# Two indirect calls of GpSimd in a row before a wait, with new orders of turns and a second queue for the last pass

**Trace summary.** How to read it: one execution, slowest core, us unless ns; L and a number is a source line. 1 busy time by engine, 2 the same in 40 slices (tenths; PEclk the granted TensorE clock), 3 DMA queues, 4 the chain that set the end, 5 groups by cost and what they waited for, 6 DMA issues and landing times.

```text
span 794.9 us, 13288 instructions
## 1 busy us (share of the span) xinstructions
PE 620.6 (78%) x4180; PEld 523.5 (66%) x4180; DVE 388.5 (49%) x1056; ACT 343.6 (43%) x667; POOL 388.9 (49%) x400
## 2 busy tenths in 40 slices
PE   2489759988697977869789859689778889977780
PEld 2389657678566967768678758357644558876770
DVE  6543116876868744532224034667777855400102
ACT  2346437734366534536544435213222224645340
POOL 1545655664465545555545555622204454455552
PEclk9989988999699999989988989989869989989795
DMA  9541113111311213221321131100301001212213
GB/s 340 185 172 38 31 44 84 37 35 58 84 34 33 65 31 94 64 38 44 90 62 40 37 90 38 33 17 14 88 9 28 17 27 34 61 40 75 66 41 109
DMA packets 45122, 50.22 MB, mean 63 GB/s; under 512 B 14456, under 2 KB 36344, under 8 KB 45056
## 3 DMA queue, kind: packets, MB, share of 16 engines
q0 software_dynamic: 11776, 24.14, 12.2%
q1 hardware_dynamic: 33280, 25.23, 10.0%
HBM read 32.04 MB, written 17.29 MB: 62 GB/s over the span
## 4 chain that ended last, share of the span: by engine, by line
PE 37%; DMA 25%; issue 20%; POOL 8%; DVE 7%; ACT 3%; POOLq 0%; ACTq 0%; DVEq 0%; SPq 0%
DMA xs<-tokens_in,idx_in 15%; PE bank L615 10%; DMA tokens_out<-ys,idx_out 9%; PE bank L595 9%; PE bank L602 4%; POOL xs L1088 4%; PE pair L735 3%; POOL tokens_out L1100 3%; PE pair L703 2%; PE pair L539 2%; PE bank L576 2%; PE pair L519 1%; PE pair L529 1%; ACT ys L902 1%; DVE x L1283 1%
## 5 line engine op out<-in xcount | busy, mean ns | idle before, releaser
L1100 POOL DMA_INDIRECT tokens_out<-ys,idx_out x184 | 192.2, 1044 | 193.5 <-ACT ys L902 77.9
L1088 POOL DMA_INDIRECT xs<-tokens_in,idx_in x184 | 186.8, 1015 | 189.5 <-issue 59.3
L615 PE MATMUL bank<-w,hT 128*128 x1288 | 187.7, 292 | 12.0 <-ACT ys L902 3.2
L615 PEld LDWEIGHTS bank<-w,hT 128*128 128x128 f32 x1288 | 172.0, 205 | 29.4 <-issue 28.2
L595 PE MATMUL bank<-xT_kept,w_up 128*128 128x128 f32 x1104 | 160.9, 293 | 13.1 <-issue 5.2
L595 PEld LDWEIGHTS bank<-xT_kept,w_up 128*128 128x128 f32 x1104 | 146.8, 206 | 27.5 <-issue 17.1
L834 ACT ACTIVATE w_up<-w 128x728 f32 (+1 forms) x184 | 128.8, 717 | 41.2 <-DVE owner L1247 19.4
L576 PE MATMUL bank<-const,xs 128*128 128x128 f32 x184 | 42.1, 304 | 89.5 <-DMA xs<-tokens_in,idx_in 88.5
L1267 DVE TENSOR_TENSOR hT<-gate,bank 128x384 f32<-128x384 f32 x92 | 50.7, 551 | 124.2 <-PE bank L595 57.2
L1283 DVE SCALAR_TENSOR_TENSOR x<-yg,cw,x 128x128 f32<-128x128 f32 x128 | 37.5, 340 | 146.4 <-DMA yg<-tokens_out 146.2
L602 PE MATMUL bank<-xT_kept,w_up 128*128 128x128 f32 x736 | 106.2, 294 | 0.2
(11 more groups left out here) (169 smaller groups left out, 629.6 us busy)
## 6 DMA issues: line engine op xcount, KB each, us to landing
yg<-tokens_out SPq DMA_DIRECT2D x64, 128.0 KB
w<-in_w SPq DMA_DIRECT2D x8, 536.0 KB, 8.2
w<-in_w SPq DMA_DIRECT2D x8, 512.0 KB
xs<-tokens_in,idx_in POOLq DMA_INDIRECT x184
tokens_out<-ys,idx_out POOLq DMA_INDIRECT x184
tokens_in<-xn SPq DMA_DIRECT2D x8, 256.0 KB
tokens_in<-xn SPq DMA_DIRECT2D x8, 254.0 KB
out<-x SPq DMA_DIRECT2D x8, 128.0 KB
```

Source lines behind the costliest of these rows:

```text
L615: last = mm(y, hT[0:n_f, n % 2, c * P:(c + 1) * P], w_of(k, e, WD[k] + c * P, P, n_f), start=(c == 0), stop=(k == 0 and c == CH[k] - 1))
L1088: pool.indirect_dma_start(xs[:, j % RING, :], None, xn_dram[KIND[f]][b], tile_rows(idx_in, b, j), engine_sem=described)\
L1100: pool.indirect_dma_start(ys_dram[b], tile_rows(idx_out, b, j), ys[:, j % RING, :], None, engine_sem=described)\
```

**Starting point.**

| | us |
|---|---|
| median of 3 runs | 792.03 (790.85 to 794.85) |
| the profiled execution's own time | 796.77 |
| its span in the profile | 794.9 |
| PE busy | 620.6 (78%) |
| PEld busy | 523.5 (66%) |
| DVE busy | 388.5 (49%) |
| ACT busy | 343.6 (43%) |
| POOL busy | 388.9 (49%) |

**Reference program.**

```python
x = L0_attn_x                                   # 2 x 1024 x 128
x = x + 0.5 * _L0_ffn_ref(_layernorm(x), ...)   # experts: silu(x Wg) * (x Wu) @ Wd, top 2 of 8
x = x + _L0_attn_ref(_layernorm(x), ...)        # RWKV, a scan over the sequence
x = x + 0.5 * _L0_ffn_ref(_layernorm(x), ...)
x = x + 0.5 * _L1_ffn_ref(_layernorm(x), ...)   # experts: silu(x we1 + be1) @ we2 + be2, top 2 of 8
x = x + _L1_attn_ref(_layernorm(x), ...)        # retention, 16 heads of 8
x = x + 0.5 * _L1_ffn_ref(_layernorm(x), ...)
```

**Modification.** Before an indirect call GpSimd now waits for the end of all calls before it only when the number of the call is even; a call with an odd number is issued behind its forerunner without that wait. The waits for data (row indices, free buffers, finished tiles) stay. The TURNS of all five engines are other orders of the same steps. In the last pass the four loads of the second result of each token and two of the four stores of the output go through ScalarE's queue, the rest through SyncE's as before. On VectorE, three waits move to the other side of a place where a program hands over its turn.

```diff
--- before.py
+++ after.py
@@ -42,10 +42,12 @@
 NGR = len(GROUPS)
 GROUP_OF = [g for g, n in enumerate(GROUPS) for _ in range(n)]
 RING = 8
+BURST = 2
 ROUND23 = 65536.0
 WHOLE = float(1 << 23)
 UP_TO_WHOLE = (P - 1) / (2 * P)
 PASSES = [(0, 0), (0, 1), (2, 0), (2, 1), (3, 0), (3, 1), (5, 0), (5, 1)]
+LAST = len(PASSES) - 1
 FIRST1 = PASSES.index((3, 0))
 H, DH = 16, 8
 NCH = S // P
@@ -89,43 +91,41 @@
 
 TURNS = {
...
     "pool":
-        "b a h b c e a h d c13 e3 c2 e c3 e c3 e2 c e c e2 g a e3 d2 e a e2 a d e f e6 d8 f d2 f d2 f d f d f d2 f d f "
...
+        "b c b h2 a2 c6 f d c2 e c a c7 e c e a e2 c3 e c e3 c a e2 d2 c e d2 e5 g e7 d9 f2 d3 f d3 f2 d f4 d f d f2 d "
...
     "sp":
-        "a2 c a b c3 b c6 b c2 a3 d a c a2 b6 a6 c2 b6 a4 b4 a2 b e b a3 d2 a b4 d e2 d e2",
+        "a d a c a b c2 b c3 b c5 a6 b4 c b2 c a2 c a4 c b6 a4 b4 a2 b2 a3 d e d a b3 d b d e4",
 }
...
@@ -375,6 +375,15 @@
 
             return dram[start:start + S, :].rearrange("(t p) d -> p t d", p=P)
 
+        def load_result(engine, b, i, s):
+            engine.dma_start(yg[:, b, s, 2 * i:2 * i + 2, :],
+                             by_token(ys_dram[b], s * S)[:, 2 * i:2 * i + 2, :]).then_inc(ld_yg[b][i], 16)
+
+        def store_result(engine, b, t):
+            engine.wait_ge(ADD[b].sem, ADD[b].done(SUB[5], f"b{t}"))
+            part = slice(b * NT + t - 1, b * NT + t + 1)
+            engine.dma_start(out[:, part, :], x[:, part, :]).then_inc(st_out, 16)
+
         def row_hot(b, s):
 
             return zT[:, b, s * HALF:(s + 1) * HALF].bitcast(F16)
@@ -438,9 +447,8 @@
                                 sp.wait_ge(st_ys[pair], 16 * (p + 1) * stored_from(pair))
                             if v:
                                 sp.wait_ge(ADD[b].sem, ADD[b].done(v - 1, f"b{NT - 1}"))
-                        for s in range(K):
-                            sp.dma_start(yg[:, b, s, 2 * i:2 * i + 2, :],
-                                         by_token(ys_dram[b], s * S)[:, 2 * i:2 * i + 2, :]).then_inc(ld_yg[b][i], 16)
+                        for s in range(1 if p == LAST else K):
+                            load_result(sp, b, i, s)
 
             def later_loads():
 
@@ -469,11 +477,9 @@
                 sp.dma_start(rope_raw, rope_in).then_inc(ld_rope, 16)
 
             def results(b):
-                for t in range(1, NT, 2):
-                    yield
-                    sp.wait_ge(ADD[b].sem, ADD[b].done(SUB[5], f"b{t}"))
-                    part = slice(b * NT + t - 1, b * NT + t + 1)
-                    sp.dma_start(out[:, part, :], x[:, part, :]).then_inc(st_out, 16)
+                for t in range(1, NT, 4 if b else 2):
+                    yield
+                    store_result(sp, b, t)
 
             for i in range(NH):
                 sp.dma_start(x[:, i * HT:(i + 1) * HT, :], x_in[:, i * HT:(i + 1) * HT, :]).then_inc(ld_x0[i], 16)
@@ -976,6 +982,13 @@
             act.wait_ge(ld_const, 16 * 2)
             nc.scalar.activation(rw_v[:, 3:4], colv[:, DECAY:DECAY + 1], ACT.Exp).then_inc(RW_EXP.sem, 1)
             weave(TURNS["act"], silus(), beside(0), beside(1), copies_w(), copies_x(), copies_y(), rwkv_weights(), retention_tables())
+            for pair in range(RING // 2):
+                act.wait_ge(st_ys[pair], 16 * (LAST + 1) * stored_from(pair))
+            act.wait_ge(ADD[1].sem, ADD[1].done(SUB[5] - 1, f"b{NT - 1}"))
+            for i in range(NT // 2):
+                load_result(act, 1, i, 1)
+            for t in range(3, NT, 4):
+                store_result(act, 1, t)
 
         @block.gpsimd
         def _(pool):
@@ -1066,10 +1079,10 @@
 
             calls = itertools.count()
 
-            def one_at_a_time():
+            def pair_done():
 
                 n = next(calls)
-                if n:
+                if n and n % BURST == 0:
                     pool.wait_ge(described, n)
 
             def gather(f, b):
@@ -1084,7 +1097,7 @@
                     if p or j >= RING:
                         before = (p, j - RING) if j >= RING else (p - 1, max(i for i in range(TILES) if i % RING == j))
                         pool.wait_ge(xT_ready, before[0] * NGR + GROUP_OF[before[1]] + 1)
-                    one_at_a_time()
+                    pair_done()
                     pool.indirect_dma_start(xs[:, j % RING, :], None, xn_dram[KIND[f]][b], tile_rows(idx_in, b, j),
                                             engine_sem=described)\
                         .then_inc(ld_xs[j % RING], 16)
@@ -1157,11 +1170,11 @@
                 rsqrt_guess(NORM[b], f, var, y)
                 newton(NORM[b], f, var, y, t)
                 V.scalar_tensor_tensor(shift, mv[:, b, :, 0], -1.0, y, ALU.mult, ALU.mult).then_inc(NORM[b].sem, 1)
-                if f:
-                    dve.wait_ge(st_xn[b], 16 * NH * n)
-                    after(NM_PE[b], f - 1, f"tr{NH - 1}")
                 for i in range(HT):
                     yield
+                    if f and i == 0:
+                        dve.wait_ge(st_xn[b], 16 * NH * n)
+                        after(NM_PE[b], f - 1, f"tr{NH - 1}")
                     V.tensor_scalar(xn[:, b, i, :], x[:, b * NT + i, :], mv[:, b, i, 0:1], y[:, i:i + 1],
                                     ALU.subtract, ALU.mult).then_inc(NORM[b].sem, 1)
 
@@ -1191,11 +1204,12 @@
                     step(V.tensor_tensor_scan(so_far[:, b, :], const[:, K_SEG:K_SEG + NT * E], is_top[:, b, :], 0.0, ALU.mult, ALU.add))
                     after(R, v, f"nth{s}")
                     step(V.scalar_tensor_tensor(pick[:, b, s, :], so_far[:, b, :], 1.0, is_top[:, b, :], ALU.is_equal, ALU.mult))
-                    after(R, v, f"pick{s}")
                     if s == 0:
+                        after(R, v, f"pick{s}")
                         step(V.scalar_tensor_tensor(lg[:, b, 1, :], pick[:, b, 0, :], BELOW, lg[:, b, 0, :], ALU.mult, ALU.add))
                     last = "rest"
                 yield
+                after(R, v, f"pick{K - 1}")
                 step(V.tensor_tensor(by_tile(sel[:, b, :]), heads(pick[:, b, 0, :], NT, E), heads(pick[:, b, 1, :], NT, E), ALU.add))
                 after(R, v, "sel")
                 step(V.tensor_tensor_scan(carry[:, b, :], const[:, K_SEG:K_SEG + E * NT], sel[:, b, :], 0.0, ALU.mult, ALU.add))
```

**Estimate beforehand.** GpSimd's indirect calls set the pace, with TensorE the limit once pauses go; 28 us of gathered-row waits, 3.7 us of last scatters, about 1 us from the second queue and 0 for turns sum to 33 us: 760 us predicted, 732 to 788.

**Effect.** Faster: a run takes 8.2% less time than it did.

The changed kernel takes 728.19 us (median; 724.66 to 732.24) against 793.44 us (790.85 to 796.61) for the kernel before: a ratio of 0.918, 95% interval 0.911 to 0.924. The prediction was 760 us with a range of 732 to 788 us.

A forecast was written before the change was run, and what follows sets the result against it.

The forecast's parts named there:

- GpSimd's calls, one at a time with a pause of about 0.75 us after each, set the pace where the change acts: GpSimd's indirect calls: 0.96 to 0.99 us each, then 0.75 to 0.78 us idle, so calls start 1.73 us apart.
- the second call of a pair starts at once and saves 0.7 us: GpSimd's call pairs: about 2.75 us instead of 3.46, so 130 us of GpSimd's time over 368 calls, mostly off the path.
- only a third of TensorE's 88.5 us of waits for gathered rows would go: TensorE's waits for gathered rows: a third goes, put at 28 us; the rest has other reasons such as routing.
- nothing else of TensorE's time but the end was open to the change: TensorE's 174 us idle: only the 88.5 us of waits for gathered rows and the end without work are open.
- The share of issue in the chain, 161 us, of which half was named as the upper bound: Issue, mostly GpSimd's pauses, in the chain that ended last: 161 us, losing at most half, 80 us.
- the new orders are worth nothing: Turns of the engines, chosen anew for the faster pace: counted as 0 us.
- the second queue at the end gives 1 us: Last pass: a second queue shortens the 3.94 us of issuing eight loads, and the additions behind it, by 1 us or so.
- the last scatters save 3.7 us: End of the kernel: the last eleven scatters, back to back from 764.67 us, lose five pauses, 3.7 us.
- the second call is stretched and the gain fails: GpSimd's pairs: second call queues behind the first's descriptors, pair still 3.4 us, about 800 us in all; chance of slower 0.10.

**Why the prediction was too small.**

The main cause of the 65 us is the pace of GpSimd's indirect calls. With the wait before every second call dropped and nothing else changed, the kernel took 733.7 us beside 795.6 us on the same chip, 62 us less. The whole change took 728.2 us beside 793.4 us.

For the pairs the forecast had 28 us of TensorE's waits for gathered rows and 3.7 us at the end, 31.7 us. The spans of the profiled executions, before and with the pairs alone, differ by 63.0 us. The 31.3 us between are 11.4 us of waits for gathered rows (39.4 us went), 13.5 us of TensorE's own busy time, of which nothing was counted, and 6.4 us of other idle time (10.1 us went). The new orders, counted as 0, added about 5 us.

**That GpSimd's calls, one at a time with a pause of about 0.75 us after each, set the pace where the change acts: right.** Before, GpSimd was taken for 623 of 794.9 us, 379 by calls and 244 by pauses, while the page's busy share of 49% leaves the pauses out. The rows of the pauses are in the view of its waits ("DMA" and "issue" before an indirect call):

```profile
POOL xs L1088 <- DMA xs<-tokens_in,idx_in: 44.9, 63, 0.8
```

**That the second call of a pair starts at once and saves 0.7 us: too large.** The traces show 0.30 us ahead of it, so a pair costs about 3.0 instead of 3.46 us. Over 184 pairs of 0.46 us that is at most 85 us of GpSimd's time, not 130. In the timeline of the kernel with the pairs alone 157 more calls than before start at most 0.35 us behind their forerunner's end, so 157 pauses are gone, 72 us; the other calls wait for data anyway or had no full pause before. This miss by itself would have made the gain smaller than predicted.

**That only a third of TensorE's 88.5 us of waits for gathered rows would go, and that nothing else of TensorE's time but the end was open to the change: this is the step that failed.** I took the pace to fall by a fifth, let a third of the waits go, and put the rest down to other reasons such as routing. But a wait for gathered rows is mostly a backlog. Gathers stand in one line with scatters behind a server that is taken for as long as TensorE is busy, and each cut pause brings forward all calls behind it. In the kernel before, GpSimd was in a call or in the pause behind one during 85.7 of those 88.5 us. One such stretch, GpSimd's timeline; TensorE, idle before each, starts on gathered rows at 468.66, 471.12 and 472.95 us (its rows are further below):

```profile
465.32 0.98 POOL L1088 DMA_INDIRECT xs<-tokens_in,idx_in  x1 [0.78 <-DMA tokens_out<-ys,idx_out]
467.08 0.97 POOL L1088 DMA_INDIRECT xs<-tokens_in,idx_in  x1 [0.78 <-DMA xs<-tokens_in,idx_in]
468.80 0.95 POOL L1088 DMA_INDIRECT xs<-tokens_in,idx_in  x1 [0.75 <-DMA xs<-tokens_in,idx_in]
470.49 0.95 POOL L1088 DMA_INDIRECT xs<-tokens_in,idx_in  x1 [0.75 <-DMA xs<-tokens_in,idx_in]
```

Pairs alone on the old orders took off 39.4 us of the waits (to 49.1 us), not 28; with the new orders 69 us went, but 17 us of them came back as other waits. Allowing only gathers to go without the wait took 37.9 us off the time, allowing only scatters 33.8 us, and the latter also cut TensorE's wait for gathers, from 88.5 to 67.0 us. In those two kernels 85 and 73 pauses are gone, so 0.45 and 0.46 us of time went for each: as much as the pause shrank, with the shorter matmuls of the next point in it. With both kinds, 157 pauses, it was 0.39 us each. The third was a guess with no row under it. The share of issue in the chain, 161 us, of which half was named as the upper bound, came nearer, with 62 us of time for a bound of 80; but the bound itself did not hold, as the pairs alone took this share to 9.8% of 731.9 us, 72 us.

**Nothing was counted for TensorE's clock: a missing term of 13 to 15 us.** The mean granted clock was 0.90 of the full 2.4 GHz before, a mix of stretches at 2.4 and at 1.2 GHz. Pairs alone raised it to 0.927, the whole change to 0.94, with the same 4180 matmuls. Busy time fell from 620.6 to 607.1 and 606.1 us. The other executions agree: 0.892 to 0.900 before, 0.920 to 0.929 with the pairs alone, 0.940 to 0.944 with the whole change. A stretch of the kernel before shows how it goes. First TensorE's timeline (start us, us, instruction, idle before), then windows of it (from:to, length, TensorE's busy us, granted clock, share and GB/s of DMA):

```profile
464.55 0.28 PE L576 MATMUL bank<-const,xs 128*128 128x128 f32 x1
468.66 0.33 PE L576 MATMUL bank<-const,xs 128*128 128x128 f32 x1 [3.83 <-DMA xs<-tokens_in,idx_in]
471.12 0.47 PE L576 MATMUL bank<-const,xs 128*128 128x128 f32 x1 [2.13 <-DMA xs<-tokens_in,idx_in]
472.95 0.47 PE L576 MATMUL bank<-const,xs 128*128 128x128 f32 x1 [1.36 <-DMA xs<-tokens_in,idx_in]
```
```profile
455.00:464.00 9.00, 7.79 (x64) 1.00 0.15 37
464.50:469.00 4.50, 0.66 (x5) 1.00 0.40 102
469.00:471.00 2.00, 0.00 (x0) 0.52 0.90 258
471.00:473.00 2.00, 0.52 (x2) 0.50 0.73 204
473.00:475.00 2.00, 2.00 (x9) 0.50 0.10 33
475.00:480.00 5.00, 5.00 (x42) 0.91 0.17 43
```

The clock fell to 1.2 GHz (0.50) at about 469 us, behind 3.83 us with no work and one matmul of 0.33 us. The matmul that takes 0.28 us at 464.55 us takes 0.47 us at 471.12 and 472.95 us, and the 2 us of unbroken work from 473 us on still run at half speed; then the clock rises again. The Trainium skill, TensorE: Matmul & The Clock Gate, "Part 1: The HAM clock gate", says that the throttled state is the default and that activity releases it; the rows here agree (0.50 behind the gaps, 0.91 in the stretch behind 2 us of unbroken work). Taking gaps out pays a second time, in shorter matmuls. But busy share alone doesn't give the clock: one execution of the new orders without pairs had 0.931 at 79% busy, one of the pairs on the old orders 0.927 at 83%. The other three of the new orders without pairs had 0.906 to 0.915, so the clock also differs between executions of one kernel.

**That the new orders are worth nothing: nearly right beside the pairs, wrong by themselves.** With the pairs they add about 5 us, the moved waits of VectorE included: 733.7 us with the old orders and 728.6 us with the new ones on the same chip (the end on one queue in both). Without the pairs the rest of the change (the orders, the second queue, three moved waits of VectorE) gave 21 us. It halves the wait for gathered rows (88.5 to 42.2 us), but TensorE then waits for other engines: its idle time fell by 16.2 us only. The two effects overlap, 62 + 21 against 67 us for both (with one queue at the end). The moved waits were not tested apart.

**That the second queue at the end gives 1 us: not shown.** The last scatter starts 12.7 us before the end with two queues and 13.8 us with one, but two other kernels with one queue, the one before and the one with the pairs alone, have 13.0 and 12.6 us. The times, 728.2 and 728.6 us, can't tell them apart.

**That the last scatters save 3.7 us: the place was right, the term too small.** Before, the last eleven scatters start within 17.3 us (764.67 to 781.94 us), with the pairs alone within 15.0 us (704.37 to 719.35 us): 2.3 us less, five pauses of 0.46 us, not of 0.75. But the backlog at the end was shorter too. Behind TensorE's last matmul six scatters were still to start before, and three with the pairs, so this matmul starts 16.0 us before the end instead of 22.4 us, 6.4 us less.

**That the second call is stretched and the gain fails: no.** The median duration of a scatter is 0.98 us after and 0.99 us before; the mean, 1.06 and 1.04 us. All 368 calls took 379.0 us before, 383.2 us with the pairs alone, 388.8 us with the whole change and 379.6 us with the wait only before every fourth call, so they don't grow with the number of calls without a wait.

What stays open: how much of the clock's part belongs to which gaps, and what the 0.30 us between two unwaited calls consist of. With the wait only before every fourth call the kernel took 715.2 us, 13.4 us less than the changed kernel with one queue at its end, and 75 more pauses were gone: 0.18 us for each. So GpSimd's pace still limits in part after the change, but TensorE limits more, with 66% of the chain that ended last.

**What to carry to other kernels.**

Before costing a change to a paced engine, add its pauses to its busy time: an engine whose page says 49% was taken for 78% of the span, as long as the busiest one was busy. When the two engines are so near to each other, don't guess that only a small part of a cut comes through: here nearly all of the 0.46 us of each came through with about 80 pauses cut, 0.39 us of each with 157, and 0.18 us of each of 75 more. It came through for both kinds of call, not only for the one that TensorE waits for. Where the other engine is TensorE with a granted clock under 1, add a term for its clock: here its busy time gave 13.5 of 63.0 us, a fifth.

**What was not expected of the hardware.**

An indirect call behind its forerunner without a wait started 0.30 us after its end, with a wait for the end 0.76 us after. The wait itself thus costs 0.46 us, and where the wait stands only before every fourth call, three calls in a row (685.14 to 687.68 us) kept that 0.30 us and 0.97 us each. Some calls take longer in every kernel: 32 of 368 took more than 1.1 us before, with 2.5 us as the longest, and 39 after, with 3.1 us. No run shows why.
